# The last attention norm's gain and shift, moved into ScalarE's copies of turned rows

### What does this kernel compute?

```python
qkv = x @ w_qkv
...                                   # 16 heads of 8, causal softmax attention
h = layernorm(x + o, g1, b1)          # (v - mean) * rsqrt(var + eps) * g1 + b1
probs = jax.nn.softmax(h @ wg, axis=-1)          # 8 experts
topv, topi = jax.lax.top_k(probs, 2)
topv = topv / topv.sum(-1, keepdims=True)
h1 = jax.nn.gelu(h @ w1[e] + bb1[e])             # per expert, 512 wide
y = h1 @ w2[e] + bb2[e]
return _layernorm(x + layernorm(h + moe, g2, b2))   # moe: the two chosen experts' y, weighted
```

### What was edited?

g1 and b1 move from the broadcast rows to the per-partition columns. DVE's in-place gain and shift go, so `xs` keeps the plain normalised rows, and these are what is scattered to the experts. Where rows have been turned, features lie on partitions, so ACT's copies to `hT` and `hTb` apply scale g1 and bias b1. The combine needs h as well: ACT issues a store of each `hT` to DRAM (`h_turned`), SP loads it over `xs` during the expert blocks, and PE turns it back, four products per step with the loaded rows as weights and the identity as the moving side, in place of one product of 512 columns.

```diff
--- before.py
+++ after.py
@@ -46,9 +46,9 @@
 TRASH = 2 * (E_N + SPARE) * P
 
 
-COLS = ["a_bq", "a_bk", "a_bg", "a_gamma", "a_beta", "x_bq", "x_bk", "x_bv", "ones_row", "k_zero",
+COLS = ["a_bq", "a_bk", "a_bg", "a_gamma", "a_beta", "x_bq", "x_bk", "x_bv", "ones_row", "k_zero", "g1", "b1",
         *(f"slot{i}" for i in range(8))]
-ROWS = ["a_bv", "a_bo", "x_bo", "g1", "b1", "g2", "b2"]
+ROWS = ["a_bv", "a_bo", "x_bo", "g2", "b2"]
 
 
 
@@ -204,6 +204,7 @@
     bankA, bankB = bank[:, 6, :], bank[:, 7, :]
 
     x2 = nc.dram_tensor("x2_scratch", (T_N, P), F32).ap()
+    h_turned = nc.dram_tensor("h_turned", (NG, P, GT, P), F32).ap()
 
     s_w, s_fill, s_set, s_choice = (ctx.enter_context(nc.semaphore(n)) for n in (
         "s_w", "s_fill", "s_set", "s_choice"))
@@ -215,6 +216,7 @@
     l_K = count("l_K", 6 * 16, 2)
     l_M = count("l_M", 2 * 16, 2)
     l_x2 = count("l_x2", 16, 4)
+    l_hs = count("l_hs", 16, 2)
     l_rows = count("l_rows", 2 * GT * 16, RB)
 
     f_xT, f_G, f_Q, f_K, f_V, f_mT, f_OT, f_out = (count(f"f_{n}") for n in
@@ -229,8 +231,8 @@
     f_xb, f_OTg = (count(f"f_{n}") for n in ("xb", "OTg"))
     f_ve, f_rs, f_nm = ([count(f"f_{n}{j}") for j in range(2)] for n in ("ve", "rs", "nm"))
 
-    f_hT, f_hTs, f_lg, f_hg, f_h, f_lgs, f_spread, f_place, f_slots = (count(f"f_{n}") for n in (
-        "hT", "hTs", "lg", "hg", "h", "lgs", "spread", "place", "slots"))
+    f_hT, f_hTs, f_lg, f_lgs, f_spread, f_place, f_slots = (count(f"f_{n}") for n in (
+        "hT", "hTs", "lg", "lgs", "spread", "place", "slots"))
 
     f_S, f_max, f_T, f_P, f_Pl, f_PV = (count(f"f_{n}") for n in ("S", "max", "T", "P", "Pl", "PV"))
 
@@ -563,7 +565,7 @@
         else:
             pe.wait_ge(*f_ql(GROUPS - 1))
         pe.wait_ge(*f_lgs(i - 1))
-        pe.wait_ge(*f_h(i))
+        pe.wait_ge(*f_y(AT["self", i]))
         pe_turn(bankA, tiles_of(AT["self", i])).then_inc(f_hT.of(i), 1)
 
     def pe_router(i):
@@ -725,7 +727,12 @@
     def act_turned_rows(i):
         act.wait_ge(*f_lg(i - 2))
         act.wait_ge(*f_hT(i))
-        act.copy(hT[i % 2][:, :], bankA).then_inc(f_hTs.of(i), 1)
+        act.wait_ge(*l_hs(i - 2))
+        act.activation(hT[i % 2][:, :], bankA, ACT.Identity, bias=column("b1"), scale=column("g1")).then_inc(f_hTs.of(i), 1)
+
+    def act_store_rows(i):
+        act.wait_ge(*f_hTs(i))
+        act.dma_start(h_turned[i].rearrange("p t n -> p (t n)"), hT[i % 2][:, :]).then_inc(l_hs.of(i), 16)
 
     def act_weights(n):
         act.wait_ge(*f_T(n))
@@ -753,6 +760,8 @@
             act_first(g, k)
         if NG * GT <= s - LT < TILES:
             act_weights(s - LT)
+        if k == 1 and CHOSEN.get(g, NG) < NG:
+            act_store_rows(CHOSEN[g])
         if 0 <= s - LP < NG * GT and (s - LP) % 2:
             results(act, s - LP)
         if k == 2 and begun(g) and kind(g) != "ret":
@@ -895,15 +904,6 @@
             dve.wait_ge(*f_xb(unmasked(g)))
         dve.tensor_tensor(tiles_of(g), bankB.rearrange("p (t d) -> p t d", d=P), tiles_of(g), ALU.add).then_inc(f_r.of(g), 1)
 
-    def dve_gain(g):
-        dve.wait_ge(*f_y(g))
-        dve.tensor_tensor(tiles_of(g), tiles_of(g), brow("g1"), ALU.mult).then_inc(f_hg.of(own(g)), 1)
-
-    def dve_shift(g):
-        i = own(g)
-        dve.wait_ge(*f_hg(i))
-        dve.tensor_tensor(tiles_of(g), tiles_of(g), brow("b1"), ALU.add).then_inc(f_h.of(i), 1)
-
     def dve_routing_constants():
         dve.wait_ge(s_w, 16 * len(mixture))
         dve.tensor_copy(trib[:, :], tri[:, :]).then_inc(s_choice, 1)
@@ -960,8 +960,6 @@
         if k == 2 and CHOSEN.get(g - 1, NG) < NG and g not in CHOSEN:
             dve_mark(CHOSEN[g - 1])
             dve_count(CHOSEN[g - 1])
-        if k == 2 and last(g - 5) and s < TILES:
-            dve_gain(g - 5)
         if 0 <= s - LT < NG * GT:
             dve_decayed(s - LT)
         if k == 0 and begun(g - 1) and kind(g - 1) == "ret":
@@ -970,8 +968,6 @@
             dve_low(g, f_qh, l_Q(g - 2), ql, qh, {"ret": "a_bq", "cross": "x_bq", "self": "k_zero"}[kind(g)], f_ql)
         if k == 2 and begun(g):
             dve_low(g, f_kh, l_K(g - 2), kl, kh, {"ret": "a_bk", "cross": "x_bk", "self": "k_zero"}[kind(g)], f_kl)
-        if k == 2 and last(g - 5) and s < TILES:
-            dve_shift(g - 5)
         if NG * GT <= s - LP < TILES and (s - LP) % 2:
             results(dve, s - LP)
         if k == 3 and begun(g) and kind(g) != "ret":
@@ -992,9 +988,6 @@
             dve_routing_constants()
         if k == 2 and CHOSEN.get(g, NG) < NG:
             dve_choose(CHOSEN[g])
-        if k == 3 and last(g - 5) and TILES <= s != BEHIND - 1:
-            dve_gain(g - 5)
-            dve_shift(g - 5)
         if k == 0 and CHOSEN.get(g - 1, NG) < NG and g in CHOSEN:
             dve_mark(CHOSEN[g - 1])
             dve_count(CHOSEN[g - 1])
@@ -1252,7 +1245,8 @@
         def act_expert_turned(s):
             act.wait_ge(*b_z(s - 2))
             act.wait_ge(*b_xT(s))
-            act.copy(hTb[s % 2][:, :], bank[:, s % 2, 0:P]).then_inc(b_xTs.of(s), 1)
+            act.activation(hTb[s % 2][:, :], bank[:, s % 2, 0:P], ACT.Identity, bias=column("b1"),
+                           scale=column("g1")).then_inc(b_xTs.of(s), 1)
 
         def act_expert(s):
             p, b = s % 2, s % 4
@@ -1297,6 +1291,12 @@
         def sp_x(q):
             sp.dma_start(x2b[:, q * MT:(q + 1) * MT, :], x_by_step[q]).then_inc(l_x.of(NG + q), 16)
 
+        def sp_h(q):
+            if q < NG // 2:
+                sp.wait_ge(*l_hs(2 * q))
+                sp.wait_ge(*l_hs(2 * q + 1))
+            sp.dma_start(xs[:, q * GT:(q + 1) * GT, 0:P], h_turned[q]).then_inc(l_x.of(2 * NG + q), 16)
+
         def dve_x(q):
             x_q = x2b[:, q * MT:(q + 1) * MT, :]
             dve.wait_ge(*l_x(NG + q))
@@ -1312,9 +1312,6 @@
         LOADS_AT = TABLE_AT + 6
         for s in range(3):
             dve_expert_weights(s)
-        if last((BEHIND - 1) // GT - 5):
-            dve_gain((BEHIND - 1) // GT - 5)
-            dve_shift((BEHIND - 1) // GT - 5)
         for s in range(NBLK + 3):
             if s % PER_SLOT == 0 and BEHIND + s // PER_SLOT < END:
                 behind(BEHIND + s // PER_SLOT)
@@ -1324,6 +1321,8 @@
                     sp.wait_ge(*l_x2(i))
             if s >= LOADS_AT and (s - LOADS_AT) % 4 == 0 and (s - LOADS_AT) // 4 < NS:
                 sp_x((s - LOADS_AT) // 4)
+            if s > EARLY_BLOCKS and (s - EARLY_BLOCKS) % 3 == 0 and (s - EARLY_BLOCKS) // 3 <= NG:
+                sp_h((s - EARLY_BLOCKS) // 3 - 1)
             if 3 <= s < NBLK:
                 dve_expert_weights(s)
             if s >= LOADS_AT and (s - LOADS_AT) % 4 == 3 and (s - LOADS_AT) // 4 < NS:
@@ -1393,7 +1392,9 @@
             if s == 0:
                 pe.wait_ge(*b_yo(NBLK - 1))
             pe.wait_ge(*g_t1(s - 4))
-            pe.matmul(acc(s), ident[:, :], xs[:, s * MT:(s + 1) * MT, 0:P], start=True, stop=False)
+            pe.wait_ge(*l_x(2 * NG + s))
+            for t in range(MT):
+                pe.matmul(acc(s)[:, t, :], xs[:, s * MT + t, 0:P], ident[:, :], start=t == 0, stop=False)
             pe.wait_ge(*g_wb(s))
             pe.matmul(acc(s), ident[:, :], y_wb[s % 3][:, :, :], start=False, stop=True).then_inc(g_h.of(s), 1)
 
@@ -1524,8 +1525,8 @@
                       X("wq_w").T[:, HEAD_ROWS], X("wk_w").T[:, HEAD_ROWS], X("wv_w").T, X("wo_w").T,
                       qkv[:, 0:P][:, HEAD_ROWS], qkv[:, P:2 * P][:, HEAD_ROWS], qkv[:, 2 * P:], N("w_o")])
     cols = np.stack([A("bq")[HEAD_ROWS], A("bk")[HEAD_ROWS], A("bg"), A("gamma"), A("beta"), X("wq_b")[HEAD_ROWS], X("wk_b")[HEAD_ROWS], X("wv_b"),
-                     ones_row, np.zeros(P, np.float32), *(np.arange(P) % 8 == i for i in range(8))], 1).astype(np.float32)
-    rows = np.stack([A("bv"), A("bo"), X("wo_b"), N("g1"), N("b1"), N("g2"), N("b2")])
+                     ones_row, np.zeros(P, np.float32), N("g1"), N("b1"), *(np.arange(P) % 8 == i for i in range(8))], 1).astype(np.float32)
+    rows = np.stack([A("bv"), A("bo"), X("wo_b"), N("g2"), N("b2")])
     c = np.ascontiguousarray
 
     def turned(v):
```

### What does the profiler show before the change?

How to read it: one execution, slowest core, us unless ns; L and a number is a source line. 1 busy time by engine, 2 the same in 40 slices (tenths; PEclk the granted TensorE clock), 3 DMA queues, 4 the chain that set the end, 5 groups by cost and what they waited for, 6 DMA issues and landing times.

```text
span 1271.3 us, 46071 instructions
## 1 busy us (share of the span) xinstructions
PE 1048.3 (82%) x17677; PEld 754.5 (59%) x17677; DVE 905.8 (71%) x2370; ACT 820.4 (65%) x1884; POOL 908.5 (71%) x859
## 2 busy tenths in 40 slices
PE   5888787888999898988888988877777789999552
PEld 2555555545555555555555555667776789999210
DVE  4776767666777898788887789975444456776485
ACT  2454555678899988676777777434443456666376
POOL 4788888866766667677877777867566656767496
PEclk9998989887999999788889899759799899999786
DMA  5564232212233322223222222112122223332463
GB/s 160 133 191 146 85 85 69 69 50 55 71 87 84 87 74 78 63 69 84 64 71 70 62 62 76 52 42 63 53 58 66 71 85 106 102 104 62 143 173 92
DMA packets 132181, 108.61 MB, mean 85 GB/s; under 512 B 19563, under 2 KB 122476, under 8 KB 131932
## 3 DMA queue, kind: packets, MB, share of 16 engines
q1 hardware_dynamic: 123548, 88.29, 25.3%
q0 software_dynamic: 8416, 17.38, 4.2%
HBM read 41.58 MB, written 26.75 MB: 54 GB/s over the span
## 4 chain that ended last, share of the span: by engine, by line
PE 49%; ACT 16%; issue 12%; DVE 11%; POOL 7%; DMA 2%; another core or an unknown queue 2%; SPq 1%; ACTq 0%; DVEq 0%; POOLq 0%
PE bank L1239 9%; PE bank L1248 9%; ACT Kz L694 4%; PE bank L554 3%; PE bank L557 3%; PE bank L619 3%; PE bank L450 3%; PE bank L524 3%; PE bank L494 2%; DVE P L851 2%; PE bank L517 2%; PE bank L457 2%; PE bank L630 2%; ACT G L1262 2%; ACT xs L739 2%
## 5 line engine op out<-in xcount | busy, mean ns | idle before, releaser
L776 POOL TENSOR_TENSOR Plo<-P 128x1024 f16<-128x1024 f32 x192 | 363.8, 1895 | 144.9 <-ACT P L733 121.1
L1291 POOL DMA_INDIRECT expert_rows<-yo,ix x135 | 170.9, 1266 | 97.3 <-DVE ix L1285 52.0
L1262 ACT ACTIVATE G<-bank,we 128x128 f32<-128x128 f32 x540 | 154.9, 372 | 105.0 <-PE bank L1239 72.0
L827 DVE TENSOR_REDUCE mx<-bank 128x16 f16<-128x1024 f32 x128 | 156.5, 1223 | 36.0 <-PE bank L472 34.6
L1248 PE MATMUL bank<-we,G 128*128 128x128 f32 x1080 | 154.0, 288 | 32.7 <-ACT G L1262 26.9
L694 ACT ACTIVATE Kz<-kh,col 128x512 f16<-128x512 f16 x256 | 167.1, 718 | 0.1
L793 POOL DMA_INDIRECT block_rows<-xs,slots x128 | 135.2, 1057 | 40.4 <-issue 34.1
L1248 PEld LDWEIGHTS bank<-we,G 128*128 128x128 f32 x1080 | 139.6, 202 | 36.2 <-ACT G L1262 29.3
L1239 PE MATMUL bank<-hTb,we 128*128 128x128 f32 x1080 | 151.0, 285 | 3.0 <-ACT hTb L1255 2.5
L517 PEld LDWEIGHTS bank<-Vh,P 64*128 64x128 bf16 x3072 | 123.4, 94 | 46.6 <-issue 31.9
L517 PE MATMUL bank<-Vh,P 64*128 64x17 f16 (+1 forms) x3072 | 143.4, 170 | 8.7 <-issue 8.5
(11 more groups left out here) (187 smaller groups left out, 2239.4 us busy)
## 6 DMA issues: line engine op xcount, KB each, us to landing
Qz<-qh SPq DMA_DIRECT2D x192, 64.0 KB
Kst<-kh SPq DMA_DIRECT2D x192, 64.0 KB
xrow<-block_rows SPq DMA_DIRECT2D x135, 65.0 KB
y_t<-expert_rows SPq DMA_DIRECT2D x16, 512.0 KB, 4.2
Qz<-ql SPq DMA_DIRECT2D x96, 64.0 KB
Kst<-kl SPq DMA_DIRECT2D x96, 64.0 KB
xT<-xt SPq DMA_DIRECT2D x16, 256.0 KB, 2.8
xs<-x SPq DMA_DIRECT2D x16, 256.0 KB, 3.9
```

Source lines behind the costliest of these rows:

```text
L776: pool.tensor_tensor(Plo[n % 3][:, :], P32[n % 3][:, :], upper(n), ALU.subtract).then_inc(f_Pl.of(n), 1)
L827: dve.tensor_reduce(columns, bank[:, S_BANK:S_BANK + 2, :].rearrange("p r (j i k) -> p r j i k", i=2, k=S), AX_X, ALU.max, negate=True).th ...
L1262: i = act.activation(G[b][:, c, :], bank[:, 2 + p, c * P:(c + 1) * P], ACT.Gelu_apprx_tanh, bias=we[b][:, B1 + c:B1 + c + 1])
L1291: pool.indirect_dma_start(ydst[:, :], bass.IndirectOffsetOnAxis(ix2[s % DEEP][:, :], 0), yo[s % DEEP][:, :], None).then_inc(b_sc.of(s), 16)
```

### What were the times without the change?

| | before |
|---|---|
| time, median of 3 runs | 1270.12 us (1264.76 to 1283.12) |
| the profiled execution, from first to last instruction | 1271.3 us |
| busy over the span: PE, DVE, ACT, POOL | 82%, 71%, 65%, 71% |
| 430 to 820 us (of the self attention's part of the stream), busy PE, DVE, ACT, POOL | 341.0, 330.9, 293.0, 284.9 us of 390; granted clock 0.90 |
| 430 to 830 us, the chain of work that ended last | DVE xs L900 (the gain) is 3.5% of it |
| 1000 to 1170 us (expert blocks), the same | 159.6, 109.9, 107.5, 114.8 us of 170; granted clock 0.99 |
| 1170 to 1272 us (mostly the combine), the same | 51.2, 64.1, 62.2, 72.6 us of 102; granted clock 0.77 |
| idle of PE before L1239 that ended with ACT's hTb, whole span | 2.5 us |

### What happened to the run time?

New time over old: 0.9649, so faster.

| | before | after |
|---|---|---|
| time, median | 1269.89 us (1264.76 to 1283.12) | 1231.11 us (1221.14 to 1245.37) |
| ratio to before | | 0.9649, 95% interval 0.9587 to 0.9711 |
| the profiled execution's span | 1271.3 us | 1244.0 us |

The change makes the kernel 3.5% faster. By the medians that is 38.8 us. The ratios here leave out executions over 1.5% longer than the fastest of their kernel, which the medians count; the profiled execution of after (1245.37 us) is one of these, so the two spans differ by only 27.3 us.

What follows compares the result with a forecast made beforehand. It took PE and DVE, 87% and 85% busy in fixed order, to bound the masked-attention stream, and PE the expert blocks. 1270 - 22 + 4 + 1 - 2 + 1 = 1252, with a higher clock 1251 us; range 1230 to 1270.

Steps and rivals of the forecast that it cites:

- What removes the time: Masked-attention stream: DVE's gain and shift, 52.2 us of DVE as listed, delay what PE needs; removing them counts 22 us.
- the size of that term: Masked-attention stream: about eleven groups at 1.5 to 3 us of PE stall give 16 to 33 us, counted as 22.
- a higher clock: Whole kernel: fewer stalls may keep the clock higher, which takes the sum from 1252 to 1251 us.
- the last groups: Last groups: they no longer wait for DVE's gain and shift, about 2 us back.
- The number of groups: Masked-attention stream: about eleven groups with a gain and shift, each with 1.5 to 3 us of stall.
- The discount for PE's next waits: Masked-attention stream: PE runs into ScalarE's key blocks or the maxima, so of 16 to 33 us only 22 count.
- The added work: Store issue, expert blocks and combine: added work gives back 4, 1 and 1 us.
- the store's issue: Stream, on ScalarE: 16 issues at about 0.6 us, partly exposed, give back 4 us.
- the blocks: Expert blocks: scaled copies add 0.17 us in each of 135 blocks, 23 us of ScalarE; PE binds, so 1 us.
- the combine: Combine: four turns replace 512 columns per step; GpSimd sets the pace, so 0 to 2 us more, say 1.
- the strongest way to be slower: Expert blocks: scaled copies delay each first matmul in full, plus 23 us; stream gains only 8; 1285 us; slower 0.05.

### Why was the prediction wrong?

It forecast 1251 us, 19 us less than before. The direction was right, and 1231.11 us just lies in its range, but the saving was 38.8 us, twice the forecast.

- **What removes the time** was named rightly: DVE's gain (3.5 us) and shift (2.8 us) sat in DVE's fixed order ahead of things that PE needs. This is the main cause, and it is shown in both directions. Leaving the two out and adding nothing gave 1226.74 us (0.9671 of before). Putting two such instructions back into the changed kernel gave 1276.32 us (1.0031 of before).
- **The step that failed is the size of that term.** For the stall the prediction counted PE's idle time alone, 1.5 to 3 us in each of eleven groups, from the one wait that it had read (PE idle 1.83 us for the keys' low part), and cut the sum to 22 us. It gave a higher clock 1 us. With 2 us for the last groups that is 25 us for the removal; the run that left the two instructions out and added nothing saved about 42 us (an estimate: 0.0329 of the 1273.01 us that the kernel before took beside it). Over ten groups of the stream, between about 505 and 697 us (the stretch, below), the change saved 30.4 us, nearly all in five of them: 20.0 us each before on average, 14.1 after. PE's idle time fell there by 12.8 us, which is 2.6 us for each of the five and within the forecast 1.5 to 3. But PE's busy time fell by 18.2 us for the same work, as the granted clock of the stretch rose from 0.85 to 0.97. This is what the sum lacked, but for its 1 us: behind such waits PE ran at about half speed, and the values' projection took 2.04 us where it takes 1.16 after the change. A second wait was missing too. The shift held up the residual that this projection needs, and in three of the five groups PE stood idle 0.8 to 1.2 us for it.
- **The number of groups** failed the other way. Eleven groups were to save alike. Five saved 29 of the 30.4 us; the other six, later in the stream, saved 3.4 us together (7.4 us in the run that added nothing). Why they saved so little is not shown.
- **How the cost splits** is shown in part. With the gain kept and only the shift left out, the kernel took 1260.31 us and the stretch 187.0 us. With throwaway products on PE in the gain's wait on top of that, it took 1251.95 us and 172.3 us, and the stretch's clock rose from 0.87 to 0.98, although DVE did the same work. The stretch without either instruction is 160.7 us, so PE's half speed is over half of what the gain alone costs there. With gain and shift both kept and both waits filled, the clock rose to 0.94 but the stretch took 186.0 us of the former 191.1, and the kernel 1272.43 us. So for the pair a higher clock alone does not bring the 18.2 us back. Whether the delays or the products that keep PE busy, which are work of their own, hold the step there stays open, and an exact split for the pair can't be given.
- **The discount for PE's next waits** was not needed in these five groups. It was argued that PE would soon run into ACT's key blocks or the maxima. There a group's step fell to 14 us, and PE is busy 149.7 of 161 us in the changed stretch: it filled the time with its own work.
- **The shares of gain and shift** are known in one order only. Without the shift the stretch fell by 4.1 us. Without the gain as well, it fell by another 26.3 us. No run left out the gain alone, so it is not shown how much the shift would cost by itself.
- **The added work** was put at 4 us for the store's issue, 1 us for the blocks and 1 us for the combine. These 6 us are neither confirmed nor refuted. An issue holds ACT's queue 0.33 us, where 0.6 was taken. The kernel without gain, shift and any of the additions has a ratio of 0.9671 against 0.9649, with overlapping intervals, and a median 4.4 us below that of the change. The changed kernel with two DVE instructions like the old ones put back, which has all the additions, has a ratio of 1.0031 (0.9994 to 1.0068): the additions cost 3.9 us by that, between -0.8 and 8.7 (an estimate, from the ratio times 1273.01 us). The copies did grow as forecast, `hTb` from 282 to 473 ns, but PE's wait for them is 1.1 us in all. The combine took 61.1 us from its first to its last weighted expert row, and 61.0 before. So the strongest way to be slower, 23 us of scaled copies in PE's way, did not come.
- **The last groups without their gain**, put at 2 us, can't be told: from the last tile of the stream to the combine's first weighted expert row the profiles of before (350.8 us), after (355.3), the run that added nothing (345.2) and the others differ by 10 us, which is more than the term.

The clock's part is of a kind with a case in the Trainium skill, "TensorE: Matmul & The Clock Gate", section "HAM oscillation — how this bites in real kernels": a wait in every turn of a loop throttles TensorE again each time, so that each turn starts at the lower rate. The traces agree, with waits of 1.8 to 2.2 us: the slow projections recur in alternate groups, and with the shift left out and the gain's wait filled all of them took 1.16 us.

### What carries over to other kernels?

Read how long an instruction takes in its place, and then everything that stands behind it in its engine's order up to the next wait of the busiest engine; two long instructions in a row can each make a wait of their own. Behind each wait, look at the length of the same product a few microseconds later: if it doubled, the wait costs more than its idle time. A rise of the clock is not in itself a gain: filling both waits raised it from 0.85 to 0.94 and left the kernel's time where it was (0.9972 of before, 0.9933 to 1.0011).

### What did the runs show of the hardware?

**A DVE instruction with two SBUF inputs stood still while POOL worked.** Where no other kernel is named, the times are of the kernel before. The gain took 0.68 us at 658.58 us, where POOL had an indirect transfer under way (658.35, 0.98 us), and 3.54 us at 578.02. In the second case it began 0.05 us behind a POOL addition (577.97, 1.18 us), was still unfinished when POOL's next subtraction began at 579.10, and ended at 581.56, which is 0.57 us after that one had ended (580.99). It seems to have waited for both. POOL's subtraction took its usual 1.89 us. The blow can fall on another instruction: in the group around 655 us the marking of the chosen experts, also with two SBUF inputs, took 3.83 us (0.22 us at 576.89), and the gain behind it took the 0.68. DVE's read of a bank beside POOL was not slower: the residual took 0.68 us at 570.15 us in the changed kernel, beside a POOL subtraction (569.36, 1.90 us), and 0.68 us in the kernel before. The Trainium skill, "SBUF — State Buffer", section "SBUF: two separate sides", says that a DVE operation with two SBUF inputs and a GpSimd operation that reads SBUF share one pair of ports as an exclusive lock, and that the loser is blocked in full; the trace agrees, with DVE, as it seems, passed over twice in a row.

**Scale and bias from a column each** made ACT's copies 0.19 us longer at both widths: 587 to 777 ns for 512 columns, 282 to 473 ns for 128. The Trainium skill, "ScalarE: Activation LUTs", section "What ACT_TABLE_LOAD costs", gives about 93 ns for each such operand; two of them make 186 ns, an estimate from that page's figure. The traces agree, with 190 and 191 ns.

**The record of the granted clock fits the length of the products, over a few us too.** In the run without the shift, the record is at half speed from 579.7 to 583.1 us and again from 589.9 to 596.8, and at full speed between them. Three windows of that run, with busy us (and instructions) of PE, PEld, DVE, ACT and POOL, then the granted clock and the DMA engines' share and GB/s:

```profile
580.00:583.00 3.00, 3.00 (x29) 2.03 (x21) 2.29 (x7) 2.77 (x5) 2.81 (x3) 0.50 0.60 171
583.00:590.00 7.00, 5.99 (x159) 3.95 (x156) 3.07 (x4) 4.66 (x7) 4.90 (x5) 0.99 0.11 33
590.00:596.00 6.00, 6.00 (x40) 3.48 (x40) 4.37 (x18) 1.17 (x2) 1.96 (x2) 0.50 0.33 91
```

The slow projection at 580.09 us (2.07 us) lies in the first of them. So after one wait of 1.79 us, which ended at 577.96, PE ran at half speed twice, for 3.4 and for 6.8 us. What brought the second is not shown.
